# A mixture-of-experts layer whose second product is turned round: GELU's outputs as weights, W2 as moving rows

### What does this kernel compute?

```python
cap = int(CF * T / NE)                       # 187 for T = 1250, NE = 8
sel_w, sel_idx = jax.lax.top_k(wm.T, cap)
xg = xf[sel_idx]
h = jax.nn.gelu(jnp.einsum('ecd,edh->ech', xg, w1) + b1[:, None, :], approximate=False)   # d 512, h 2048
out = jnp.einsum('ech,ehd->ecd', h, w2) + b2[:, None, :]
weighted = out * sel_w[..., None]
of = jnp.zeros((T, D), x.dtype).at[sel_idx.reshape(-1)].add(weighted.reshape(-1, D))
```

### Which lines change?

In the second layer the hidden activations (128 hidden features x 128 slots) become TensorE's weights and the rows of W2 (512 columns) the moving data. The slots are cut as 128 and 60 where they were 96 and 92; the second block of weights holds the high parts of the 60 (padded to 64) on one half and their low parts on the other. The result has slots on partitions, so it isn't transposed. VectorE sums it with b2 in the third piece of the next expert, ScalarE scales it in place, and b2 is loaded for each expert by a DMA of its own. The first layer has four PSUM banks where it had three. In mixing, the transposes of the normalized rows and the gate go behind the second half of the aggregation and the attention, and the logits behind the additions to X.

```diff
-    SB = 96
+    SB, HALF = P, P // 2
-    ROWS = 2 * SB
+    ROWS = SB + HALF
-        hid = em("hid", [P, HT, 2 * SLOTS], F32R)
+        hid = em("hid", [P, HT, 2 * ROWS], F32R)
...
                 aggregate(t, 0)
-                turn_xn2(t - 1)
                 if not last_one:
                     spread(t + 1)
                 aggregate(t, 1)
+                turn_xn2(t - 1)
+                attend(t)
                 pe.wait_ge(xn2T_ready, t)
                 gate(t - 1)
-                attend(t)
...
-            PH, PX, PO = (bank[0], bank[1], bank[4]), (bank[2], bank[3]), (*bank[5:8], bank[4])
+            PH, PX, PY = (bank[0], bank[1], bank[4], bank[7]), (bank[2], bank[3]), (bank[5], bank[6])
...
-            def turn_out(e):
-
-                pe.wait_ge(yT_ready, e + 1)
-                for c in range(2):
-                    for d in range(KD):
-                        last = tr(PX[c][0:BLOCKS[c].stop - BLOCKS[c].start, d * P:(d + 1) * P], yT[:, d, BLOCKS[c]], ident[:])
-                    last.then_inc(y_out, 1)
...
+            def slot_product(q, slot, row):
+
+                w_hi, w_lo = parts[:, slot, 0, row, :], parts[:, slot, 1, row, :]
+                first_hi, rest, first_lo = hid[:, q, 0:SB], hid[:, q, SB:2 * SB], hid[:, q, 2 * SB:]
+                begins, ends = q == 0, q == HT - 1
+                mm(PY[0][:], first_hi, w_hi, start=begins, stop=False)
+                mm(PY[0][:], first_hi, w_lo, start=False, stop=False)
+                mm(PY[0][:], first_lo, w_hi, start=False, stop=ends)
+                mm(PY[1][:], rest, w_hi, start=begins, stop=False)
+                return mm(PY[1][:], rest, w_lo, start=False, stop=ends)
...
-                            for d in range(KD):
-                                if q == 0 and d == KD - 1:
-                                    pe.wait_ge(pre_ready, e * HT + (HT + 2))
-                                last = split_product(PO[d], c % WR, j, d, hid[:, q, :], q == 0, q == HT - 1)
+                            if q == 0 and not first:
+                                pe.wait_ge(y_summed, e * 2)
+                            last = slot_product(q, c % WR, j)
...
-            def cross_y(e):
-
-                act.wait_ge(piece_out, e * NCH + 2 * NCH)
-                for d in range(KD):
-                    av(y_cross[:, d, :], PO[d][:, SLOTS:2 * SLOTS], ACT.Identity, bias=b2T[:, ds(e * KD + d, 1)]).then_inc(y_cross_ready, 1)
-
-            def take_y(e):
-                act.wait_ge(y_out, e * 2 + 1)
-                act.wait_ge(y_free, e + 1)
-                av(y[:, 0, :], PX[0][0:SB, :], ACT.Copy, scale=slot_w[:, ds(e, 1), 0]).then_inc(y_ready, 1)
+            def load_b2(e):
+                act.dma_start(b2_all[:], b2[ds(e, 1), :].rearrange("e d -> (e d)").partition_broadcast(P)).then_inc(b2_in, 16)
+
+            def weigh_y(e):
+                for c, n in enumerate((SB, HALF)):
+                    act.wait_ge(y_summed, e * 2 + (c + 1))
+                    av(y[0:n, c, :], y[0:n, c, :], ACT.Copy, scale=slot_w[0:n, ds(e, 1), c]).then_inc(y_ready, 1)
...
-                if not first:
-                    take_xn2(t - 1)
                 if left > 1:
                     next_q(t + 2)
                 act.wait_ge(agg_out, t * 2 + 2)
                 av(agg_neg[:], PG[0:TP, :], ACT.Relu, scale=-1.0).then_inc(agg_parts, 1)
                 av(agg_pos[:], PG[0:TP, :], ACT.Relu).then_inc(agg_parts, 1)
+                if not first:
+                    take_xn2(t - 1)
...
-                if not first:
-                    logits(t - 1)
                 dve.wait_ge(agg_parts, t * 2 + 1)
...
                 v.tensor_tensor(xt, xt, PM[0:TP, :], ALU.add).then_inc(x2_step, 1)
+                if not first:
+                    logits(t - 1)
...
-                v.tensor_tensor(hid[:, q:q + 2, SLOTS:], gel[:, q % 4:q % 4 + 2, :], hid[:, q:q + 2, 0:SLOTS].bitcast(F32),
+                two = slice(q % 4, q % 4 + 2)
+                v.tensor_tensor(hid[:, q:q + 2, 2 * SB:], gel[:, two, 0:SB], hid[:, q:q + 2, 0:SB].bitcast(F32), ALU.subtract)
+                v.tensor_tensor(hid[:, q:q + 2, ROWS:ROWS + SLOTS - SB], gel[:, two, SB:], hid[:, q:q + 2, SB:SLOTS].bitcast(F32),
                                 ALU.subtract).then_inc(hid_lo_ready, 1)
...
-            def add_y(e):
-
-                dve.wait_ge(piece_out, e * NCH + 2 * NCH)
-                for d in range(KD):
-                    dve.wait_ge(y_cross_ready, e * KD + (d + 1))
-                    last = v.tensor_tensor(yT[:, d, :], PO[d][:, 0:SLOTS], y_cross[:, d, :], ALU.add)
-                last.then_inc(yT_ready, 1)
-
-            def take_y(e):
-                dve.wait_ge(y_out, e * 2 + 2)
-                dve.wait_ge(y_free, e + 1)
-                v.tensor_scalar(y[0:SLOTS - SB, 1, :], PX[1][0:SLOTS - SB, :], slot_w[0:SLOTS - SB, ds(e, 1), 1], None,
-                                ALU.mult).then_inc(y_ready, 1)
+            def sum_y(e, n):
+
+                if n == 0:
+                    dve.wait_ge(piece_out, e * NCH + 2 * NCH)
+                    dve.wait_ge(b2_in, e * 16 + 16)
+                    dve.wait_ge(y_free, e + 1)
+                    v.tensor_tensor(y[:, 0, :], PY[0][:], b2_all[:], ALU.add).then_inc(y_summed, 1)
+                elif n == 1:
+                    v.tensor_tensor(y_low[:], PY[1][HALF:P, :], b2_all[HALF:P, :], ALU.add).then_inc(y_low_ready, 1)
+                else:
+                    dve.wait_ge(y_low_ready, e + 1)
+                    v.tensor_tensor(y[0:HALF, 1, :], PY[1][0:HALF, :], y_low[:], ALU.add).then_inc(y_summed, 1)
...
-                            v.tensor_reduce(pre[:, q % 4, :], PH[q % 3][:, 0:2 * SLOTS].rearrange("p (a s) -> p s a", a=2),
+                            v.tensor_reduce(pre[:, q % 4, :], PH[q % 4][:, 0:2 * SLOTS].rearrange("p (a s) -> p s a", a=2),
                                             AX_X, ALU.add).then_inc(pre_ready, 1)
+                        if c == 2 and j < 3 and not first:
+                            sum_y(e - 1, j)
```

More of the change, by code:

```diff
@@ L97, in gps_layer @@
     EARLY, LATE = LEAD + 1, 2
-    assert SLOTS >= CAP and CH == KD and WR == NCH
+    assert ROWS >= SLOTS >= CAP and CH == KD and WR == NCH
     xn2_rows = nc.dram_tensor("xn2_rows", (N, D), F32, kind="Internal").ap()
@@ L118, in gps_layer @@
         b1T = keep("b1T", [P, NE * HT])
-        b2T = keep("b2T", [P, NE * KD])
         gwT = keep("gwT", [P, KD, NE])
@@ L207, in gps_layer @@
         b1_row = first("b1_row", [NE * HT, P])
-        b2_row = first("b2_row", [NE * KD, P])
         second = Region(nc, late)
@@ L258, in gps_layer @@
         xgT = em("xgT", [P, KD, 2 * SLOTS], F32R)
-        yT = em("yT", [P, KD, SLOTS])
-        y_cross = em("y_cross", [P, KD, SLOTS])
         y = em("y", [SB, 2, D])
+        y_low = em("y_low", [HALF, D])
+        b2_all = em("b2_all", [P, D])
         pre = em("pre", [P, 4, SLOTS])
@@ L272, in gps_layer @@
         slot1h = em("slot1h", [TP, 2, T, ROWS], BF16)
-        slot_map = em("slot_map", [VALS, 2, ROWS])
+        slot_map = em("slot_map", [VALS, 2, 2 * SB])
         rows_zeroed = sem("rows_zeroed"); edges_in = sem("edges_in"); x_in = sem("x_in")
@@ L309, in gps_layer @@
         hid_out = sem("hid_out"); pre_ready = sem("pre_ready"); hid_hi_ready = sem("hid_hi_ready")
-        hid_lo_ready = sem("hid_lo_ready"); gelu_done = sem("gelu_done"); y_cross_ready = sem("y_cross_ready"); yT_ready = sem("yT_ready")
-        y_out = sem("y_out"); y_ready = sem("y_ready"); y_stored = sem("y_stored")
+        hid_lo_ready = sem("hid_lo_ready"); gelu_done = sem("gelu_done"); b2_in = sem("b2_in"); y_low_ready = sem("y_low_ready"); y_summed = sem("y_summed")
+        y_ready = sem("y_ready"); y_stored = sem("y_stored")
         EDGE_STEPS, EXP_AT, GEN_STEPS = 8, 2, 9
@@ L439, in _ @@
             g.memset(xg[:], 0.0)
+            g.memset(slot_map[:], 0.0)
+            for at in (SLOTS, ROWS + HALF - (ROWS - SLOTS)):
+                g.memset(hid[:, :, at:at + ROWS - SLOTS].bitcast(F32), 0.0)
             g.iota(vals[:, :, :, 0], [[0, T], [0, NE]], base=0, channel_multiplier=1, allow_small_or_imprecise_dtypes=True)
@@ L459, in add_rows @@
             def add_rows(e):
-                pool.wait_ge(y_ready, 2 * e + 4)
+                pool.wait_ge(y_ready, 2 * e + 2)
                 for c, n in enumerate(FILLED):
@@ L534, in _ @@
                 last.then_inc(pe_setup, 1)
-            pe.wait_ge(small_in, 80)
+            pe.wait_ge(small_in, 64)
             ps = begin(S_SMALL)
             tr(ps[:, 0:NE * HT], b1_row[:], ident[:])
-            tr(ps[:, 128:128 + NE * KD], b2_row[:], ident[0:NE * KD, 0:NE * KD])
             for k in range(KD):
@@ L798, in expert @@
                     if c == NP - 1 and not last_one:
-                        pe.wait_ge(y_ready, e * 2 + 2)
                         if first:
@@ L807, in expert @@
                             pe.wait_ge(pre_ready, e * HT + (q + 1))
```

(64 more changed lines are left out.)

### What did one profiled run look like?

How to read it: one execution, slowest core, us unless ns; L and a number is a source line. 1 busy time by engine, 2 the same in 40 slices (tenths; PEclk the granted TensorE clock), 3 DMA queues, 4 the chain that set the end, 5 groups by cost and what they waited for, 6 DMA issues and landing times.

```text
span 710.3 us, 14044 instructions
## 1 busy us (share of the span) xinstructions
PE 628.6 (88%) x4512; PEld 561.5 (79%) x4512; DVE 549.4 (77%) x1245; ACT 337.6 (48%) x718; POOL 161.2 (23%) x182
## 2 busy tenths in 40 slices
PE   2998999998999999962478999999999999999993
PEld 2877777777777777751258899999999999999992
DVE  4499999999745656549977959888897979798851
ACT  2531111121243343323016658686886958586841
POOL 4500000000000000010013404436361625345341
PEclk9699999999999999985558999999999999999997
DMA  8900000000001111134043573967767695949511
GB/s 237 253 1 1 0 0 0 0 0 0 3 0 59 34 53 43 44 111 183 0 146 115 191 244 121 285 205 245 239 212 247 197 316 176 303 154 279 179 23 22
DMA packets 43935, 87.38 MB, mean 123 GB/s; under 512 B 2510, under 2 KB 2673, under 8 KB 43908
## 3 DMA queue, kind: packets, MB, share of 16 engines
q1 hardware_dynamic: 40367, 80.80, 34.1%
q0 software_dynamic: 3072, 6.13, 4.3%
q10 hardware_dynamic: 468, 0.10, 0.1%
HBM read 78.85 MB, written 8.18 MB: 123 GB/s over the span
## 4 chain that ended last, share of the span: by engine, by line
PE 63%; DVE 21%; issue 8%; ACT 2%; DVEq 2%; DMA 1%; POOL 1%; SPq 0%; ACTq 0%; POOLq 0%
PE bank L787 18%; PE bank L788 12%; PE bank L578 8%; PE bank L660 5%; PE bank L550 5%; DVE pre L1520 3%; PE bank L602 3%; PE bank L593 3%; DVE parts L1482 2%; DVE hid L1495 2%; PE bank L526 2%; DMA raw_qk<-in_L_mix_W_qkv_dram 1%; DVE slot1h L1466 1%; DVE X L1291 1%; PE bank L781 1%
## 5 line engine op out<-in xcount | busy, mean ns | idle before, releaser
L997 ACT ACTIVATE parts<-raw 128x512 fp32r<-128x512 f32 x256 | 142.4, 618 | 33.4 <-PE bank L788 30.2
L787 PE MATMUL bank<-xgT,parts 128*128 128x376 f32 x512 | 151.7, 339 | 3.2 <-DVE pre L1520 1.8
L787 PE MATMUL bank<-hid,parts 128*128 128x376 f32 x512 | 152.0, 338 | 1.4 <-DVE pre L1520 1.4
L788 PE MATMUL bank<-xgT,parts 128*128 128x256 f32 x512 | 144.0, 281 | 0.0
L788 PE MATMUL bank<-hid,parts 128*128 128x256 f32 x512 | 143.9, 281 | 0.0
L1482 DVE TENSOR_TENSOR parts<-raw,parts 128x512 fp32r<-128x512 f32 x192 | 122.8, 681 | 24.3 <-ACT parts L997 23.0
L787 PEld LDWEIGHTS bank<-xgT,parts 128*128 128x128 f32 x512 | 97.3, 190 | 4.1 <-DVE pre L1520 2.3
L787 PEld LDWEIGHTS bank<-hid,parts 128*128 128x128 f32 x512 | 96.2, 188 | 3.7 <-DVE pre L1520 3.2
L788 PEld LDWEIGHTS bank<-xgT,parts 128*128 128x128 f32 x512 | 98.9, 193 | 0.0
L788 PEld LDWEIGHTS bank<-hid,parts 128*128 128x128 f32 x512 | 96.7, 189 | 0.0
L468 POOL TENSOR_TENSOR parts<-raw,parts 128x512 fp32r<-128x512 f32 x32 | 41.3, 1290 | 179.2 <-ACT parts L997 179.2
(11 more groups left out here) (245 smaller groups left out, 918.5 us busy)
## 6 DMA issues: line engine op xcount, KB each, us to landing
raw<-in_L_ffn_w_dram SPq DMA_DIRECT2D x64, 1024.0 KB, 6.2
out_dram<-X SPq DMA_DIRECT2D x10, 250.0 KB
xn_rows<-xn_t SPq DMA_DIRECT2D x10, 250.0 KB
X<-in_x_dram SPq DMA_DIRECT2D x1, 2240.0 KB
raw_qk<-in_L_mix_W_qkv_dram SPq DMA_DIRECT2D x1, 2048.0 KB, 9.0
raw_g<-in_L_gnn_W_dram SPq DMA_DIRECT2D x1, 1024.0 KB, 18.3
Wv<-in_L_mix_W_qkv_dram SPq DMA_DIRECT2D x1, 1024.0 KB, 21.4
Wo<-in_L_mix_W_out_dram SPq DMA_DIRECT2D x1, 1024.0 KB, 21.8
```

The lines of the kernel that those rows point to most:

```text
L787: mm(ps[:, 0:2 * SLOTS], parts[:, slot, 0, row, cols], moving, start=start, stop=False, skip_group_check=True)
L788: return mm(ps[:, 0:WIDE], parts[:, slot, 1, row, cols], moving[:, 0:WIDE], start=False, stop=stop, skip_group_check=True)
L997: av(parts[:, c % WR, 0, j, :], raw[:, c % WR, j, :], ACT.Copy).then_inc(w_hi_ready, 1)
```

### How long did it take before?

| what | value |
|---|---|
| time, median of 3 runs | 712.21 us (712.07 to 716.51) |
| the profiled execution's own time | 712.01 us |
| its span in the profile | 710.3 us |
| TensorE matmul busy | 628.6 us (88%) |
| TensorE weight load busy | 561.5 us (79%) |
| VectorE busy | 549.4 us (77%) |
| ScalarE busy | 337.6 us (48%) |
| GpSimd busy | 161.2 us (23%) |
| matmuls of the second layer, L787 and L788 on hid | 1024, of 338 and 281 ns each |
| chain that ended last | PE 63%, DVE 21%, issue 8% |

### What did the forecast say?

The prediction took TensorE to bound the kernel where the second layer is changed, with VectorE as busy in the first layer's third piece. Sum: 712.2 - 6.1 + 2.4 - 0.9 + 1.6 - 2.2 = 707.0 us, range 701.5 to 711.5.

### Did it help?

Run time went up by 13.7%.

The changed kernel took 811.57 us (median of 4 runs, 810.79 to 812.12), the kernel before 713.75 us (4 runs) beside it. The ratio is 1.137, with a 95% interval from 1.132 to 1.141: 98 us slower. The profiled execution has a span of 810.4 us, against 710.3.

A forecast was written before the change was run, and what follows sets the result against it.

The forecast's parts named there:

- VectorE's added work: First layer's third piece: cut subtraction and three 512-wide sums add about 1 us per expert; TensorE stalls 0.2 us, 1.6 in all.
- The second layer's products: Second layer: 80 matmuls of 512 columns take 18.8 us against 18.5, costing about 0.3 us per expert, 2.4 in all.
- The transposes of the result: After the second layer: eight transposes go, 0.87 us on the chain in seven experts, saving 6.1 us.
- Mixing: Mixing stage: the new order removes TensorE's wait before the transposes, saving 0.25 us in each of nine tiles, 2.2 us.
- The expected gain at the end: Kernel's end: three additions and the scaling replace added halves, transposes and scaling; estimated 0.9 us shorter.
- The way to a slower kernel that the prediction named: Every expert: VectorE's added work outruns four banks and holds TensorE another 1.8 us, about 721 us; slower by over 1%: 0.08.

### Why was the prediction wrong?

The prediction was 707.0 us (701.5 to 711.5), and the changed kernel took 811.6.

**The main cause: the second gather and scatter of each expert, with 59 rows instead of 91.** The prediction had no term for them. It took "the slots are cut as 128 and 60" as a matter of TensorE's weights and passed over the indirect DMAs that follow the same cut. With 59 rows, a prime, the queue of these DMAs had 13,440 packets instead of 3,072 for nearly the same bytes (6.21 and 6.13 MB), and the gathers landed after up to 12.4 us instead of 6.5. TensorE idled 5.9 us per expert for them and came back at the lower clock (1.2 GHz), at which the eight transposes behind the wait took 2.85 us and not 1.85. This is the main cause of the measured time. With 60 rows gathered and 56 scattered (three rows of each expert not added) the kernel took 735.7 us, 76 us less; the gather's one row alone brought 57 us (755.0 us). The kernel before, with 89 rows (also a prime) in place of 91, took 836.9 us. The Trainium skill's page "DMA: Bandwidth & Descriptors", section "Why a DMA increments its semaphore by 16 and not by 1", says that a DMA is spread over the largest number of engines up to 16 that divides its slowest dimension. By that rule 128 and 96 rows go to 16 engines, 91 to 13, 60 to 15, 56 to 14, 59 and 89 to one. The trace doesn't say on which engine a packet ran, but its packets agree: 91 rows moved with 39 packets of two rows and 13 of a single one, and 59 rows with 29 packets of two rows, one of one row and 15 x 29 packets of 8 bytes. No run separates what the single engine's share of rows costs from what the packets of 8 bytes cost; they came together.

**The term that was mis-sized: VectorE's added work.** The prediction counted about 1 us per expert more on VectorE, of which TensorE would feel 0.2 us, 1.6 us in all. The change cuts VectorE's subtraction that makes the low part of GELU's output (hid) in two. In the changed kernel's trace the two pieces take 95.4 us where the one took 71.6, 3.0 us more per expert for this alone. Taking the second subtraction out of the kernel with mended row counts brought 20.3 us (735.7 to 715.4); that takes away its work together with the cut. The same cut alone, made in the kernel before, cost 37 us (712.4 to 749.3), of which 11.9 us are waits for a gather that became late by it. What the cut alone costs in the changed kernel wasn't measured. I had priced a cut as the start of one more instruction. But these subtractions, with both operands in SBUF, are held up by GpSimd's: in the changed kernel 25 of the 64 pieces of 120 columns meet a GpSimd subtraction, take 1.37 us on average and end 0.14 us after it, and the other 39 take 0.27 us. The Trainium skill's page "SBUF — State Buffer", in "SBUF: two separate sides", describes this as an exclusive lock on a pair of ports that VectorE and GpSimd share: a VectorE instruction with two SBUF inputs and a GpSimd instruction that reads SBUF shut each other out, and the one that starts first holds the ports to its end. The traces agree, by the 0.14 us after GpSimd's end at which the pieces end. The rows for it were in the profile before: the same subtraction, uncut, stood there with 0.53 us and with 1.2 to 1.4 us, and its mean of 1.12 us for 376 columns, beside 0.68 us for 512 columns in VectorE's split of the weights, should have been asked about.

**A term that was missed: the transposes of the gathered rows.** The eight transposes of an expert took 0.83 us before (96 and 92 rows in turn), started 0.08 us apart, and take 1.85 us (128 and 60 rows in turn), started some 0.23 us apart, with the gather in time. The rows in all are the same, 752. From the start of the last product ahead of them to that of the first behind them it is 2.0 us, 1.3 us more than before, some 9 us over seven experts. The Trainium skill's page "TensorEngine Tiling (Array Packing)", in its key properties, says that a change of tiling mode drains TensorE. If the transposes of 60 rows run in a mode of their own, every second one would be such a change. The spacing would fit that, but no run changed the order of the transposes, so the reason for the longer time stays open.

**What was right.** The second layer's products: the 80 of the new form start 0.233 us apart, 18.7 us, against 18.5 for the 64 pairs of the old form; the prediction said 18.8. The transposes of the result, 0.87 us per expert, are gone. Mixing gained more than the 0.25 us per tile that were counted: 0.38 us per tile, from 11.33 to 10.95 us, some 3.4 us in nine. The expected gain at the end (0.9 us) turned into a loss of 13.7 us in the changed kernel, because the last sum waits for the slow scatter; with both row counts mended it is 12.8 us from the last product's start to the end, 0.8 us less than the 13.6 before. With row counts mended and the second subtraction left out (so not the whole computation), the kernel took 715.4 us against 712.4, the same within the noise (ratio 0.998 to 1.005). Its profiled execution has a span 5.2 us longer than that of before: it reaches the first expert's transposes 4.6 us later although mixing is shorter, takes 1.4 us more for the seven steps from one expert to the next, and is 0.8 us shorter behind them. In a step, 1.3 us for the transposes of the gathered rows and 0.2 us for the products, less 0.87 us of transposes of the result, would make 0.6 us; 0.2 us were measured. The way to a slower kernel that the prediction named, VectorE holding TensorE for 1.8 us more in every expert, came about: 2.3 us per expert went with the second subtraction. It was the smaller part of the 98 us, and only 8% were given to a slower kernel.

**Open.** In the changed kernel and its four variants the first product of the adjacency stage starts at 41.6 to 43.3 us, and the first weights of 2 MB land 10.6 to 11.6 us after their issue; in the kernel before and its two variants it is 38.2 to 39.4 us and 8.6 to 9.0 us. What in the change moves that load isn't known.

### What carries over to other kernels?

When a block size changes, follow it to every instruction that takes its row count from it, the DMAs above all: here 59 and 89 rows were slow and 56, 60 and 91 were not, and one dummy row (60 for 59) was worth 57 us. Before VectorE's instructions with two SBUF operands are cut or added beside GpSimd's, look in the timeline at how long the same instruction takes with GpSimd busy and quiet; a spread of 0.5 to 1.4 us for one shape was a wait for the other engine here, and two pieces could each pay for it. And a gather that isn't on the chain has a slack that should be read before anything in its stage is moved: the cut of one VectorE instruction made TensorE wait 11.9 us for it.

### What did the hardware show unexpectedly?

A gather of 59 rows of 2 KB landed 12.3 us after its issue among the weight loads, and its packets started over 7.7 us when alone; 60 rows needed 0.8 us. The cost isn't only the moving: GpSimd took 3.4 us to issue a scatter of 59 rows, which has packets of 8 bytes as well, where it took 1.5 us for 91 rows and 1.9 us for 56. A VectorE subtraction of 120 columns took 0.27 us alone and up to 1.38 us beside GpSimd. And eight transposes that alternate between 128 and 60 rows took 1.85 us where eight of 96 and 92 rows took 0.83 us.
